# Splitting one DMA semaphore into several, and reordering the weight loads at the start of a transformer layer

### What is the reference?

```python
def reference(x, Wq, Wk, Wv, Wg1, Wg2, g_norm_weight, Wo, weight, bias):
    # x: (8, 2048, 1024), one batch element to a core; all weights float32
    x = x + layernorm(attn(layernorm(x), Wq, Wk, Wv, Wg1, Wg2, g_norm_weight, Wo))
    x = x + layernorm(ffn(layernorm(x), weight, bias))
    return x

def attn(x, ...):                       # gated linear attention, 8 heads of 128
    q, k, v = silu(x @ Wq.T), x @ Wk.T, x @ Wv.T
    z = cumlogsumexp(k, axis=1)
    k = exp(k - z)
    S_t = exp(z_{t-1} - z_t) * S_{t-1} + outer(k_t, v_t)
    o_t = (q_t @ S_t) * 128 ** -0.5
    gate = x @ Wg1.T @ Wg2.T
    o = o * rsqrt(mean(o * o) + 1e-5) * g_norm_weight
    return (o * silu(gate)) @ Wo.T

def ffn(x, weight, bias):               # both factors rounded to MX-FP6, blocks of 32
    return dequant(mx_quantize(x)) @ dequant(mx_quantize(weight)).T + bias
```

### What was edited?

Five semaphores each take the place of the `ld` and `gd` pair. The four big casts sit on four semaphores, so that they don't wait for each other, and the cast of Wo is moved ahead of those of Wg1 and Wg2 (which wait for the cast of Wk and of Wq). The transposing loads of Wk, Wq, Wv and Wo sit on four semaphores and are issued in turn, one of each weight for each block of 128 columns. The loads of Wg1 stay one behind the other on the semaphore of Wq, and that of Wg2 goes to the semaphore of Wk. The loads of Wf, the stores of its quantized form and its transposing loads get semaphores that still let only one of each kind be in flight.

```diff
-DMA_SEMS = {"ld", "gd", "st"}
+DMA_SEMS = {"ld", "l2", "l3", "l4", "l5", "gd", "g2", "g3", "g4", "g5", "st"}
...
         cast_toks = {}
-        for nm, dst, src in [("k", sc_k, wk_h), ("q", sc_q, wq_h), ("v", sc_v, wv_h),
-                             ("g1", sc_g1, wg1_h), ("g2", sc_g2, wg2_h),
-                             ("o", sc_o, wo_h)]:
-            cast_toks[nm] = S.add("gpsimd", dma(dst, src), inc="gd", inc_n=16)
+        for nm, dst, src, sem in [("k", sc_k, wk_h, "gd"), ("q", sc_q, wq_h, "g2"),
+                                  ("v", sc_v, wv_h, "g3"), ("o", sc_o, wo_h, "g4"),
+                                  ("g1", sc_g1, wg1_h, "gd"),
+                                  ("g2", sc_g2, wg2_h, "g2")]:
+            cast_toks[nm] = S.add("gpsimd", dma(dst, src), inc=sem, inc_n=16)
 
         wT_tok = {}
-        for nm, dstl, src in [("k", wkT, sc_k), ("q", wqT, sc_q), ("v", wvT, sc_v),
-                              ("o", woT, sc_o)]:
-            tk = None
-            for i in range(8):
-                tk = S.add("sync",
-                           (lambda dst, s: lambda e: e.dma_start_transpose(out=dst, in_=s))(
-                               dstl[i][:], src[0:D, i * 128:(i + 1) * 128]),
-                           deps=[cast_toks[nm]], inc="ld", inc_n=16)
-            wT_tok[nm] = tk
+        tsem = {"k": "l2", "q": "l3", "v": "l4", "o": "l5"}
+        tsrc = {"k": sc_k, "q": sc_q, "v": sc_v, "o": sc_o}
+        tdst = {"k": wkT, "q": wqT, "v": wvT, "o": woT}
+        for i in range(8):
+            for nm in ["k", "q", "v", "o"]:
+                wT_tok[nm] = S.add(
+                    "sync",
+                    (lambda dst, s: lambda e: e.dma_start_transpose(out=dst, in_=s))(
+                        tdst[nm][i][:], tsrc[nm][0:D, i * 128:(i + 1) * 128]),
+                    deps=[cast_toks[nm]], inc=tsem[nm], inc_n=16)
         tk = None
         for i in range(8):
             tk = S.add("sync",
                        (lambda i: lambda e: e.dma_start_transpose(
                            out=wg1T[:, i * 128:(i + 1) * 128],
                            in_=sc_g1[0:128, i * 128:(i + 1) * 128]))(i),
-                       deps=[cast_toks["g1"]], inc="ld", inc_n=16)
+                       deps=[cast_toks["g1"]], inc="l3", inc_n=16)
         wT_tok["g1"] = tk
         wT_tok["g2"] = S.add("sync",
...
-                             deps=[cast_toks["g2"]], inc="ld", inc_n=16)
+                             deps=[cast_toks["g2"]], inc="l2", inc_n=16)
...
                 tld = S.add("sync", dma(x2b[2][:], wf_h[j * 128:(j + 1) * 128, :]),
-                            deps=[S.bfree(x2b[2])], inc="ld", inc_n=16)
+                            deps=[S.bfree(x2b[2])], inc="l5", inc_n=16)
...
                 tst = S.add("gpsimd", dma(sc_wd[j * 128:(j + 1) * 128, :], xd[:]),
-                            deps=[tq], inc="gd", inc_n=16)
+                            deps=[tq], inc="g5", inc_n=16)
...
                                out=wdT[i][:], in_=sc_wd[0:D, i * 128:(i + 1) * 128]))(i),
-                           deps=wd_done, inc="ld", inc_n=16)
+                           deps=wd_done, inc="l4", inc_n=16)
```

More of the change, by code:

```diff
@@ L178, in build_nc @@
         sems = {}
-        for name in ["ld", "gd", "st", "t", "v", "a", "p"]:
+        for name in ["ld", "l2", "l3", "l4", "l5", "gd", "g2", "g3", "g4", "g5",
+                     "st", "t", "v", "a", "p"]:
             sems[name] = es.enter_context(nc.semaphore(name))
```

### What did one profiled run look like?

How to read it: one execution, slowest core, us unless ns; L and a number is a source line. 1 busy time by engine, 2 the same in 40 slices (tenths; PEclk the granted TensorE clock), 3 DMA queues, 4 the chain that set the end, 5 groups by cost and what they waited for, 6 DMA issues and landing times.

```text
span 1956.3 us, 9796 instructions; the slowest of 8 cores (1946.1 to 1956.3 us)
## 1 busy us (share of the span) xinstructions
PE 584.7 (30%) x2716; PEld 283.2 (14%) x2716; DVE 759.1 (39%) x1100; ACT 548.3 (28%) x773; POOL 54.4 (3%) x50
## 2 busy tenths in 40 slices
PE   0010020010435252433443434333333425243311
PEld 0000000000212121212121211112121212121200
DVE  0100176867342515151525242534334252515254
ACT  0100011011332433334342434243424243332411
POOL 0000000000000000000000000000000000000000
PEclk9985565555666666666657666666666666666655
DMA  8833101010200000000000000000000000000000
GB/s 89 118 75 75 43 16 32 16 44 16 49 11 11 11 11 11 11 11 22 0 22 0 22 11 11 11 11 11 11 11 11 11 11 11 11 11 0 11 11 11
DMA packets 52139, 43.79 MB, mean 22 GB/s; under 512 B 46036, under 2 KB 46164, under 8 KB 51798
## 3 DMA queue, kind: packets, MB, share of 16 engines
q0 software_dynamic: 3328, 19.40, 5.2%
q1 hardware_dynamic: 48758, 23.78, 5.2%
HBM read 30.59 MB, written 19.40 MB: 26 GB/s over the span
## 4 chain that ended last, share of the span: by engine, by line
DVE 34%; PE 21%; ACT 20%; DMA 13%; issue 9%; POOL 2%; DVEq 1%; ACTq 0%; SPq 0%; POOLq 0%
PE P L445 14%; DVE sB L351 5%; DVE sF L357 5%; DVE qF L357 5%; PE tpB L419 2%; DMA wkT<-sc_k 2%; POOL o2t L750 2%; ACT sF L460 2%; ACT sF L456 2%; DVE sB L309 2%; DVE qF L364 2%; DVE qF L374 2%; DVE sB L324 2%; DMA wvT<-sc_v 1%; DVE qF L331 1%
## 5 line engine op out<-in xcount | busy, mean ns | idle before, releaser
L419 PE MATMUL tpB<-idn,xd 128*128 128x128 bf16 x128 | 16.2, 306 | 403.3 <-DVE xd L380 403.3
L445 PE MATMUL P<-wkT,xn1f 128*128 128x512 bf16 x256 | 88.9, 523 | 56.9 <-DMA wkT<-sc_k 38.8
L295 ACT ACTIVATE sB<-qF 128x1024 bf16<-128x1024 f32 x24 | 25.1, 1046 | 271.6 <-DVE qF L290 271.6
L445 PE MATMUL P<-woT,o2f 128*128 128x512 bf16 x256 | 91.7, 537 | 26.5 <-ACT o2f L428 19.9
L445 PE MATMUL P<-wdT,xdf 128*128 128x512 bf16 x256 | 92.8, 542 | 18.6 <-ACT xdf L428 10.2
L357 DVE TENSOR_TENSOR sF<-qF,sB 128x1024 f32<-128x1024 f32 x72 | 88.2, 1225 | 7.5
L419 PE MATMUL tpB<-idn,xn1tok 128*128 128x128 bf16 x128 | 16.2, 306 | 244.8 <-ACT xn1tok L495 244.8
L465 DVE TENSOR_SCALAR stf<-stf 128x1 f32<-128x1 f32 x32 | 4.9, 154 | 214.7 <-ACT qF L460 214.7
L456 ACT ACTIVATE qF<-P 128x1024 f32<-128x1024 f32 x16 | 16.4, 1023 | 251.4 <-PE P L540 251.4
L351 DVE TENSOR_SCALAR sB<-qF 128x1024 bf16<-128x1024 f32 x96 | 66.6, 694 | 38.0 <-ACT qF L337 30.4
L465 DVE TENSOR_SCALAR st<-st 128x1 f32<-128x1 f32 x32 | 4.9, 153 | 185.3 <-ACT sF L460 185.3
(11 more groups left out here) (132 smaller groups left out, 1515.9 us busy)
## 6 DMA issues: line engine op xcount, KB each, us to landing
xin<-x SPq DMA_DIRECT2D x16, 512.0 KB
out<-x3b POOLq DMA_DIRECT2D x16, 512.0 KB, 2.9
x2b<-Wf SPq DMA_DIRECT2D x8, 512.0 KB
sc_k<-Wk POOLq DMA_DIRECT2D x1, 2048.0 KB, 22.3
sc_q<-Wq POOLq DMA_DIRECT2D x1, 2048.0 KB, 22.9
sc_v<-Wv POOLq DMA_DIRECT2D x1, 2048.0 KB, 20.4
sc_o<-Wo POOLq DMA_DIRECT2D x1, 2048.0 KB, 21.5
sc_wd<-xd POOLq DMA_DIRECT2D x8, 256.0 KB, 4.1
```

The lines of the kernel that those rows point to most:

```text
L419: mm = e.transpose(out=tp[:, h * 128:(h + 1) * 128], in_=src_bf16[:, h * 128:(h + 1) * 128], identity=idn[:])
L445: mm = e.matmul(out=P[pair][:, sl], lhsT=xnf[:, i * 128:(i + 1) * 128], rhs=wT[i][:, sl], start=(i == 0), stop=(i == 7))
```

### How long did it take before?

| | before |
|---|---|
| time, median of 3 runs | 1962.23 us (1960.41 to 1962.3) |
| the profiled execution's own time | 1957.95 us |
| its span on the slowest core | 1956.3 us (cores: 1946.1 to 1956.3) |
| busy: PE, VectorE, ScalarE, GpSimd | 30%, 39%, 28%, 3% |
| chain that ended last: VectorE, PE, ScalarE, DMA | 34%, 21%, 20%, 13% |
| mean granted TensorE clock | 0.640 of full speed |

### What happened to the run time?

The kernel now needs 3.0% less time.

| | before | after |
|---|---|---|
| time, median of 8 runs each | 1960.0 us (1958.02 to 1967.57) | 1902.21 us (1898.03 to 1905.98) |
| ratio, 95% interval | | 0.9699 (0.9682 to 0.9716) |
| the profiled execution's own time | 1957.95 us | 1903.57 us |
| span of the slowest core | 1956.3 us | 1901.7 us |
| mean granted TensorE clock | 0.640 | 0.651 |

The change took 57.8 us off. The page shows the same work on every engine. The granted TensorE clock differs in the opening: it was 0.56 of full speed, on the mean, in the serial transposing stretch before, and 1.00 (its upper level, 2.4 GHz) in the one that took its place. TensorE has 5.2 and 2.4 us of work there, so the gain does not hang on it.

What follows compares the result with a forecast made beforehand. The issue of Wf's first block was taken to set the end: transposes start near 113 us, take 42, Wg1 and Wg2 19 or 20, so Wf is issued near 174, 56 earlier; 1962 - 56 = 1906 us, between 1884 and 1936.

Steps and rivals of the forecast that it cites:

- the issue of Wf's first block sets the end: Opening: Wf's first block, issued at 229.7 us, would be issued near 174, 56 earlier, and the whole program shifts as much.
- the transposing loads carry the gain: Transposing stretch: the 32 big transposes are where time is won, 42 us with four in flight instead of 107.
- the casts gain little: Opening casts: DMA engines already 0.92 busy during one; back to back they end near 93 us instead of near 101.2.
- The start of the transposing loads: After the casts: they end near 93 us, left-over small loads take about 20 us, so transposes start near 113 us.
- The 32 loads: Transposing stretch: about 1.3 us of transfer each, the rest hidden by four in flight; 42 us, ending near 155.
- Wg1 and Wg2, still serial: Before Wf's issue: the eight Wg1 loads stay serial, with Wg2 19 or 20 us instead of 21.6.
- The rival in which transposing loads don't overlap: Opening: no transposing overlap and constants starved behind four casts; Wf issued at 240 us, time 1972; slower was given 0.05.
- overlap only by half: Transposing stretch: if transposes overlap only by half, the time is 1935 us; no chance of its own given.
- The rival's second half: Opening casts: the constants starve behind four casts, part of the case with Wf at 240 us and time 1972.

### Why was the prediction right?

The main cause of the 57.8 us: the transposing loads of Wk, Wq, Wv and Wo run four in flight, all 32 in 56.0 us, where 31 of them had taken 106.9 us one behind the other. So the first block of the feed-forward weight Wf, whose quantization stands on VectorE ahead of nearly all of attention, is issued at 173.8 us instead of 229.7.

- **That the issue of Wf's first block sets the end: shown.** It came 55.9 us earlier on the slowest core, and the way from it to the end stayed the same (1726.6 and 1727.9 us); on the mean of the eight cores it came 58.1 us earlier and the end 58.0. Moving the load of that one block ahead of the transposing loads took 37 us more off, though the attention weights were ready only 1.4 us earlier on the mean, and 9 on the slowest core.
- **That the transposing loads carry the gain: shown.** With them overlapped and the casts put back one behind the other the kernel took 1894.97 us, all of the gain. With only the casts overlapped it took 1963.14 us, 4.4 us more than before.
- **That the casts gain little: right.** The DMA engines were 0.92 busy within the first cast already, and four together ran at 0.99. The last big cast landed near 84 us instead of 100, but the small loads that used to lie between the casts then took 13.6 us behind them, and with only the casts overlapped Wf was issued 4.0 us later on the mean of the cores.
- **The start of the transposing loads, forecast near 113 us, was mis-sized: it came at 97.9.** Three steps made up the forecast: the casts end near 93 us, one constant waits through all four, and eight small loads then take 20 us. The casts ended near 84 us, 9 earlier. Two constants waited, 41.9 and 39.4 us, two casts long each, so one load fewer was left; and the last one left, of x, was not waited for, since the transposing loads no longer share its semaphore. From 84.3 to 97.9 us is 13.6, 6 less than forecast.
- **The 32 loads, forecast at 32 x 1.3 = 42 us, were mis-sized the other way: 56 us.** The 1.3 us was the busy share of the serial stretch, 0.38, times 3.36 us for one load (84 us over 25 loads; the trace has 24, at 3.48 us, which gives 1.3 as well). With four in flight the DMA engines were full (1.02), at 1.75 us for each load on the slowest core and 1.51 on the quickest. With half of each load's rows left out (so half of four weights was missing from the computation) the stretch took 41 us with the engines 0.64 busy, paced by SyncE's issue of 1.18 us; so it is the data, not the issue, that holds full loads back.
- **Wg1 and Wg2, still serial, were forecast at 19 or 20 us and took 19.9.**

The two mis-sized terms cancel on the slowest core (15 us early, 14 us long), which is why 1906 us came so near the 1902.2 measured. The mechanism and the gate were right; the closeness is partly luck.

The rival in which transposing loads don't overlap is refuted by the 56 us; overlap only by half would have put them midway between 42 and 107 us (and the time, by the prediction's own terms, near 1939 us, not the 1935 that it gives). The rival's second half, constants that starve behind the casts, is there in part: with only the casts overlapped the kernel took 4.4 us more than before.

### What carries over to other kernels?

When all engines are nearly idle for the first eighth of a span, follow the chain to the one load that the first long stretch of work waits for, and count the transfers put serially ahead of it; the gain is what that one load moves, not the busy time. A serial transfer's length times its DMA share can be too low a price for it with others in flight: here 1.3 us became 1.75 us when the engines filled (1.44 with the casts put back one behind the other). Moving that load forward in the issuing order (37 us for one block of eight) is then a gain of its own, beside making what stands ahead of it shorter. When the slowest core is not the same one in two runs, compare the means of the cores: they gave 58.1 us for the issue and 58.0 for the end.

### What was not expected of the hardware?

A small load beside a running cast neither goes ahead nor waits for all casts. The 32 KB of one constant took 21.05 us beside one cast and 41.9 us when four were queued, with the last cast landing near 84 us. The Trainium skill, "DMA: Bandwidth & Descriptors", section "Queues, rings and completion order", says that each DMA engine goes round between the queues that have work, packet by packet. The trace agrees: in the packet records of the changed kernel this constant is 128 packets of 256 B, which start in eight groups of 16 (five of the seven steps between them are 4.4 to 5.2 us), while a 32 KB packet of the casts took 4.8 us (median). In the kernel before, five of the eight groups start within 0.5 us of each other, when its one cast ended.

The full-size transposing stretch differs from core to core of one execution: from the first of these loads to the issue of Wf went 75.9 us on core 1 (97.9 to 173.8) and 67.5 us on core 4, as the issues show for each:

```profile
L215 SPq DMA_TRANSPOSE wkT<-sc_k x8: 1238/1256/1461, 96.3 to 138.8; - x8
...
L184 SPq DMA_DIRECT2D x2b<-Wf x8: 327/328/531, 163.8 to 398.1; - x8
```

The DMA engines of both cores were full over 98 to 146 us (shares of 1.01 and 0.99), but moved 153 GB/s on core 1 and 178 on core 4. From the first transposing load to the first of Wg1 it was 48.4 to 56.6 us over the eight cores; with half the data it was 41.3 to 42.8. That points to something the cores share, which no run here isolated.
